# A GRU solved by sweeps: refilling the candidate's bank from ScalarE, and the convergence verdict ahead of the last layer

**Profiler page.** How to read it: one execution, slowest core, us unless ns; L and a number is a source line. 1 busy time by engine, 2 the same in 40 slices (tenths; PEclk the granted TensorE clock), 3 DMA queues, 4 the chain that set the end, 5 groups by cost and what they waited for, 6 DMA issues and landing times.

```text
span 88.1 us, 1912 instructions; the slowest of 8 cores (86.0 to 88.1 us)
## 1 busy us (share of the span) xinstructions
PE 76.4 (87%) x552; PEld 64.8 (74%) x552; DVE 69.9 (79%) x271; ACT 56.7 (64%) x219; POOL 15.8 (18%) x22
## 2 busy tenths in 40 slices
PE   6896277977999999999999999999989999999600
PEld 6884156744686676758999999999979999878400
DVE  0002999999998999999999999999996499969200
ACT  4138072355669999999999999999962397330000
POOL 0002475999300000000000000000003960000000
PEclk9999995555559999999999999999998589999999
DMA  1968100000000000000000000000000000000120
GB/s 35 221 208 282 60 7 0 0 0 0 4 4 0 0 0 0 7 0 4 0 0 0 0 7 0 4 0 0 4 0 7 0 0 0 0 0 0 60 71 0
DMA packets 1343, 2.17 MB, mean 25 GB/s; under 512 B 284, under 2 KB 1204, under 8 KB 1332
## 3 DMA queue, kind: packets, MB, share of 16 engines
q1 hardware_dynamic: 1188, 1.84, 7.3%
q10 hardware_dynamic: 144, 0.20, 0.7%
HBM read 1.78 MB, written 0.26 MB: 23 GB/s over the span
## 4 chain that ended last, share of the span: by engine, by line
PE 54%; DVE 21%; issue 8%; DMA 7%; ACT 2%; SPq 2%; DVEq 0%
PE bank L296 34%; PE bank L401 8%; DVE update L654 7%; DMA ident<-identity 7%; DVE state_round L658 6%; DVE reset_round L650 4%; PE bank L465 4%; PE bank L459 2%; DVE in_high L823 2%; PE bank L407 2%; PE bank L419 1%; PE bank L452 1%; ACT cand L560 1%; PE bank L412 1%; DVE in_full L814 1%
## 5 line engine op out<-in xcount | busy, mean ns | idle before, releaser
L296 PE MATMUL bank<-in_high,ident_round 128*128 128x256 f32 x62 | 21.5, 393 | 3.6 <-DVE in_high L823 3.6
L560 ACT ACTIVATE cand<-bank 128x128 f32<-128x128 f32 x60 | 16.6, 277 | 8.1 <-PE bank L296 7.3
L654 DVE SCALAR_TENSOR_TENSOR update<-z_gate,cand 128x128 f32<-128x128 f32 x64 | 20.9, 327 | 0.8 <-ACT cand L560 0.7
L296 PE MATMUL bank<-state_full,w_rec_sb 128*128 128x128 f32 x112 | 19.4, 296 | 0.2 <-DVE state_full L658 0.2
L557 ACT ACTIVATE z_gate<-bank 128x128 f32<-128x128 f32 x60 | 16.7, 279 | 0.0
L296 PEld LDWEIGHTS bank<-state_full,w_rec_sb 128*128 128x128 f32 x112 | 15.1, 189 | 0.8 <-ACT bank L568 0.3
L296 PEld LDWEIGHTS bank<-in_high,ident_round 128*128 128x128 f32 x62 | 12.6, 227 | 4.3 <-issue 2.8
L658 DVE TENSOR_TENSOR_SCAN state_round<-z_gate,update 128x129 f16<-128x129 f32 x32 | 13.7, 428 | 0.0
L658 DVE TENSOR_TENSOR_SCAN state_full<-z_gate,update 128x129 f32<-128x129 f32 x28 | 11.7, 418 | 0.0
L296 PE MATMUL bank<-reset_full,w_rec_sb 128*128 128x128 f32 x56 | 10.9, 276 | 0.4 <-ACT cand L560 0.4
L296 PE MATMUL bank<-state_round,w_rec_round 128*128 128x128 f16 x64 | 10.7, 250 | 0.5
(11 more groups left out here) (92 smaller groups left out, 118.4 us busy)
## 6 DMA issues: line engine op xcount, KB each, us to landing
moe_w<-w_moe SPq DMA_DIRECT2D x1, 968.0 KB
x_sb<-x_t SPq DMA_DIRECT2D x2, 128.0 KB, 3.1
out_t<-out_sb SPq DMA_DIRECT2D x2, 128.0 KB, 1.7
w_in_sb<-w_in ACTq DMA_DIRECT2D x1, 192.0 KB, 3.4
w_rec_sb<-w_rec SPq DMA_DIRECT2D x1, 192.0 KB, 5.1
ident<-identity SPq DMA_DIRECT2D x1, 64.0 KB, 5.7
small_sb<-small SPq DMA_DIRECT2D x1, 37.5 KB, 3.1
sel_sb<-selectors SPq DMA_DIRECT2D x1, 24.0 KB
```

The costliest lines, as they stand in the source:

```text
L296: return pe.matmul(dst, lhs, rhs, start=start, stop=stop, skip_group_check=True)
L560: return act.activation(row_tokens(cand, b, count), bank_of(H, b, count), ACT.Tanh)
L654: return dve.scalar_tensor_tensor(out=update[:, b:b + count, 1:SLOT], in0=z_gate[:, b:b + count, 1:SLOT], scalar=1.0, in1=by_row(row_token ...
```

**Old kernel.**

| What | before |
|---|---|
| time, median of 3 runs | 90.22 us (89.72 to 90.77) |
| the profiled execution: span of its slowest core | 88.1 us (all cores: 86.0 to 88.1) |
| PE busy | 76.4 us (87%) |
| DVE busy | 69.9 us (79%) |
| ACT busy | 56.7 us (64%) |
| POOL busy | 15.8 us (18%) |
| chain that ended last | PE 54%, DVE 21%, issue 8%, DMA 7%, ACT 2% |

**Computes.**

```python
def step(H, xs):
    xz, xr, xh = xs
    Z = jax.nn.sigmoid(xz + H @ Whz.T + bhz)
    R = jax.nn.sigmoid(xr + H @ Whr.T + bhr)
    H_tilda = jnp.tanh(xh + R * H @ Whh.T + bhh)
    H_new = Z * H + (1.0 - Z) * H_tilda
    Y = H_new @ Whq.T + bhq
    return (H_new, Y)
...
x = x + _L0_cond_ref(x, ...)      # the GRU's Y
x = x + _L1_cond_ref(x, cond_1024, ...)   # shared and routed experts
```

**Patch.** In the fp32 sweeps ACT copies H's input part into the bank, right after the tanh that closes a chunk; PE's two seeds of H for these sweeps, POOL's subtraction and the tensor `in_low` are gone. DVE counts the unchanged elements before `gate_hidden`, PE adds the counts after `out_shared` of chunk 1, and DVE writes the flag between the two `gate_hidden`. The fallback uses products over all 512 columns and the exact fp32 input.

```diff
-        in_low = sb("in_low", [P, GATES, N], F32R)
...
-        count_ps = banks[0][0:1, 0:1]
+        count_ps = routed_ps[1][0][0:1, 0:1]
+        all_rows = [banks[gate * CHUNKS] for gate in range(GATES)]
...
             def seed_of_cand(item):
 
-                if item + B >= ITEMS:
+                if item + B >= FULL_ITEM:
                     return
-                if next_full(item):
-
-                    pe.wait_ge(low_done, CHUNKS)
...
-                seed(H, chunk_of(item), next_full(item))
+                seed(H, chunk_of(item))
...
             def cand_of_item(item):
-                if not opens_chunk(item):
+                if opens_chunk(item):
+                    if is_full(item):
+                        pe.wait_ge(h_seeded, refills(item))
+                else:
...
+            def count(turn):
+
+                if turn == 0:
+                    pe.wait_ge(still_counted, 1)
+                    pe.wait_ge(gelu_done, nth_of_two(0, 1, 1))
+                    pe.matmul(count_ps, still_count[:, :], ones[:, 0:1], start=True, stop=True).then_inc(count_done, 1)
...
                 out_shared(turn, 1)
+                count(turn)
                 out_routed(turn, 0)
...
+            def exact(gate, data):
+
+                add(all_rows[gate][:, :], ident[:, :], in_full[:, gate, :], start=True)
+                return add(by_row(all_rows[gate][:, :]), w_rec_sb[:, gate * P:(gate + 1) * P], data, stop=True)
...
+            def refill_h(item):
+
+                if closes_chunk(item) and next_full(item):
+
+                    act.wait_ge(cand_done, item + 1)
+                    c = chunk_of(item)
+                    act.wait_ge(in_held, GATES - 1)
+                    act.activation(gate_bank[H][c], tokens(in_full[:, H, :], c), ACT.Copy).then_inc(h_seeded, 1)
+
             for item in range(B, ITEMS + 2):
                 if item > B + 1:
                     refill_r(item - 2)
                     act.wait_ge(h_pre, swept(item - 2))
                     candidates((item - 2) % B).then_inc(cand_done, 1)
+                    refill_h(item - 2)
...
+            def settle():
+                dve.wait_ge(count_done, 1)
+                dve.tensor_scalar(settled[:, :], count_ps, P * B * SLOT - 0.5, None, ALU.is_ge).then_inc(settled_known, 1)
...
-                gate_hidden(turn, 0)
-                gate_hidden(turn, 1)
                 if turn == 0:
                     count_still()
+                gate_hidden(turn, 0)
+                if turn == 0:
+                    settle()
+                gate_hidden(turn, 1)
...
-            for c in range(CHUNKS):
-                pool.wait_ge(high_done, GATES if c == 0 else GATES + 2)
-                pool.wait_ge(r_high_done, 1)
-                pool.tensor_tensor(in_low[:, :, c * CN:(c + 1) * CN], in_full[:, :, c * CN:(c + 1) * CN],
-                                   in_high[:, :, c * CN:(c + 1) * CN].bitcast(F32), ALU.subtract).then_inc(low_done, 1)
```

More of the change, by code:

```diff
@@ L170, in gru_moe_program @@
         zeroed, bias_ready, rounded, wide_cond = sem("zeroed"), sem("bias_ready"), sem("rounded"), sem("wide_cond")
-        in_done, in_kept, in_held, high_done, r_high_done, low_done = sem("in_done"), sem("in_kept"), sem("in_held"), sem("high_done"), sem("r_high_done"), sem("low_done")
-        r_seeded, z_seeded = sem("r_seeded"), sem("z_seeded")
+        in_done, in_kept, in_held, high_done, r_high_done = sem("in_done"), sem("in_kept"), sem("in_held"), sem("high_done"), sem("r_high_done")
+        r_seeded, z_seeded, h_seeded = sem("r_seeded"), sem("z_seeded"), sem("h_seeded")
         r_pre, z_pre, h_pre = sem("r_pre"), sem("z_pre"), sem("h_pre")
@@ L296, in add, with seed @@
                 return pe.matmul(dst, lhs, rhs, start=start, stop=stop, skip_group_check=True)
[L298 to L303, removed]
+            def seed(gate, c):
+                add(gate_bank[gate][c], ident_round[:, :], tokens(in_high[:, gate, :], c), start=True)
             def recur(gate, b, data, full, count=1):
@@ L342, in seeds_of_gates @@
                         pe.wait_ge(r_high_done, 1)
-                seed(R, chunk_of(item), False)
-                seed(Z, chunk_of(item), False)
+                seed(R, chunk_of(item))
+                seed(Z, chunk_of(item))
             def seed_of_cand(item):
-                if item + B >= ITEMS:
+                if item + B >= FULL_ITEM:
                     return
-                if next_full(item):
-                    pe.wait_ge(low_done, CHUNKS)
                 if item >= B:
@@ L498, in _ @@
             experts(0)
-            pe.wait_ge(still_counted, 1)
-            pe.wait_ge(hid_r_done, nth_of_two(0, 0, 1))
-            pe.matmul(count_ps, still_count[:, :], ones[:, 0:1], start=True, stop=True).then_inc(count_done, 1)
+            def exact(gate, data):
+                add(all_rows[gate][:, :], ident[:, :], in_full[:, gate, :], start=True)
+                return add(by_row(all_rows[gate][:, :]), w_rec_sb[:, gate * P:(gate + 1) * P], data, stop=True)
             with if_unsettled(pe):
@@ L507, in _ @@
                     take_turn(pe, pe_turn)
-                    for c in range(CHUNKS):
[L509 to L512, removed]
+                    exact(R, state_end[:, :, 0:T])
+                    exact(Z, state_end[:, :, 0:T]).then_inc(act_turn, 1)
                     take_turn(pe, pe_turn)
[L514 to L517, removed]
+                    exact(H, by_row(reset_full[:, :])).then_inc(act_turn, 1)
                 take_turn(pe, pe_turn)
@@ L626, in _ @@
                     take_turn(act, act_turn)
[L627 to L630, removed]
+                    act.activation(r_full[:, :], all_rows[R][:, :], ACT.Sigmoid)
+                    act.activation(z_gate[:, :, 1:SLOT], by_row(all_rows[Z][:, :]), ACT.Sigmoid).then_inc(dve_turn, 1)
                     take_turn(act, act_turn)
-                    for c in range(CHUNKS):
-                        last = candidates(c * CB, CB)
-                    last.then_inc(dve_turn, 1)
+                    act.activation(cand[:, :], all_rows[H][:, :], ACT.Tanh).then_inc(dve_turn, 1)
                 experts(1)
@@ L877, in _ @@
             experts(0)
-            dve.wait_ge(count_done, 1)
-            dve.tensor_scalar(settled[:, :], count_ps, P * B * SLOT - 0.5, None, ALU.is_ge).then_inc(settled_known, 1)
             with if_unsettled(dve):
```

**After the run.** The changed kernel takes 87.25 us (median of 7 runs, 85.89 to 89.73) against 90.22 us (89.72 to 90.77).

The account below looks back on a forecast made before the run. DVE was taken to set the pace in the fp32 sweeps, busy 4.00 of 4.00 us. The terms: 90.2 - 2.7 (subtractions) + 0.4 (split, half clock) + 0.3 (ACT's copy) = 88.2 us, range 86.9 to 89.9 us.

Parts of the forecast that it names:

- the largest term: First sweeps: without POOL's two subtractions, a DVE cast and an update are no longer stretched, 1.45 + 1.27 = 2.7 us less.
- a zero for the end: Last stage: count's product ahead of the output products adds 0.1 us, verdict leaving the end saves 0.1 us; sum 0.
- ACT's copy: Fp32 sweeps: one more ACT copy per chunk just fits, 0 to 0.05 us for some 13 chunks, 0.3 us added.
- 0.4 us off the 2.7 us: First sweeps: POOL's expert-weight split collides as before, only earlier, and TensorE's half clock may last; 0.4 us of gain lost.
- The prediction's way to a slower kernel: Fp32 sweeps: copy delays each R sigmoid 0.38 us, DVE waits; 4.9 us, 92.7 us total; slower by over 1%: 0.09.
- PE's dropped seeds buy nothing in these sweeps: Fp32 sweeps: dropping PE's two candidate-bank seeds per chunk frees PE but shortens nothing DVE waits for; counted 0.

**Why the prediction missed the size.**

The forecast was 88.2 us, 2.0 us faster; the kernel became 4.0 us faster, about 86.2 us, under the 86.9 us at which its range began. The direction and the largest term were right; a zero for the end was the step that failed, and ACT's copy was sized at a quarter of its cost. Without the end, the stages sum to -1.8 us, near the forecast's 2.0, but that is luck: the first sweeps gained 0.9 us more than the 2.3 us (2.7 less 0.4) that it had counted, and the copy cost 1 us more.

- The main cause of the gain is that POOL no longer subtracts remainders in the first sweeps. While POOL subtracts (1.9 us each), a DVE cast took 1.71 us instead of 0.26 and an update 1.55 us instead of 0.28. With the subtractions alone put into the changed kernel, the stretch from DVE's first to its tenth update rose from 10.56 to 13.65 us; with them alone taken from the kernel before, it fell from 13.7 to 11.1 us and the median span from 87.2 to 84.4 us. So they cost 2.6 to 3.1 us, and the prediction's 2.7 us for the two stretched instructions was a good reading. The Trainium skill, page "SBUF — State Buffer", section "Who interferes with whom", says that a DVE instruction with two SBUF inputs contends with a GpSimd instruction that reads SBUF, that casts can contend too, and that whoever issues first makes the other block fully. The traces agree: in the changed kernel with the subtractions put in, both DVE instructions started after the subtraction (12.16 after 11.79, 15.27 after 14.80 us) and ended 0.15 us after its end, and in the kernel before they ended 0.15 us after it as well.
- The prediction took 0.4 us off the 2.7 us for POOL's later split of the weights, which moves forward, and for TensorE's half clock. Nothing had to be taken off: the stage fell by 3.2 us between the two kernels, and the fp16 sweeps behind it, part of them at half clock in both kernels, by 0.1 us. The split's instructions of 0.8 us stretch DVE in both kernels, and where they stand made no loss that the stages show.
- The prediction gave ACT's new copy of H's input part at most 0.05 us a chunk, 0.3 us in all, on the ground that the copy fits into ACT's time. It cost 0.086 us a chunk and 1.27 us in all, with 14 copies; with PE seeding again, the two cores at a clock of 0.94 had 1.772 us a chunk and 26.76 us for the stage, against 1.856 and 28.04 us. The prediction's way to a slower kernel, in which each copy delays the next sigmoid of R by 0.38 us and DVE waits for all of it, had the right mechanism at four times its size: the following sigmoid was delayed by 0.32 us, but DVE waited for only 0.09 us of it (and its total, 90.2 - 2.7 + 0.4 + 4.9, is 92.8 and not 92.7 us). Counting ACT's total time was the wrong test. The right one was the place: the copy stands between a tanh and the sigmoid that DVE's next reset needs, it delays that by 0.32 us, and the slack there was 0.23 us. That PE's dropped seeds buy nothing in these sweeps fits the measurements, as the delay and the slack account for the whole loss, but no kernel dropped them alone.
- The prediction counted 0 for the last stage and the end: 0.1 us more for the count's product, 0.1 us less for the flag. This is the step that failed. The stage became 0.31 us longer, which is the place of the count and the flag (15.36 us with both moved back). And the tail after the last output instruction fell from 4.66 to 2.58 us, of which the prediction had nothing: it looked at the flag, and the tail was PE's branch over the fallback. In the kernel before, that branch took 2.8 to 4.0 us on the eight cores, where ACT's took 0.04 us, and the span ended 0.3 us after it; in the changed kernel it took 0.36 us. It isn't the flag: moved back, the tail stayed at 2.2 to 2.5 us. With only the fallback's code exchanged in the kernel before, with the same instructions executed, the branch took 0.2 to 0.4 us and the tail fell to 2.2 us. With flag and fallback both as before but the rest of the change in place, PE's 28 seeds gone with it, they were 0.36 us and 2.2 to 2.4 us as well.

The terms as the profiles have them: -3.2 (subtractions), +1.27 (ACT's copy), +0.31 (count and flag), -2.1 (tail), and -0.1 each for the start and the fp16 sweeps: -3.9 us, within the interval of 3.5 to 4.6 us. In other kernels without the subtractions the first sweeps took 0.3 to 0.6 us longer than in the changed one, so up to that much of the first term can be scatter.

What PE waits for in the long branch is, by the traces, its code: in all 16 cores with a long branch (of the kernel before and of that without the subtractions) a packet of 16384 bytes of a DMA queue that the profile names "instruction" started while the branch ran, and the branch ended 1.3 to 1.4 us after it had landed; in the 72 cores with a short one this packet started after the branch had ended. That the packet holds the place that PE jumps to is inferred from these times. What stays open is why that code was there in one kernel and not in the other. The branch was long only in the two kernels whose PE program has both 28 seeds more in the sweeps and 12 products more in the fallback, and short as soon as one of the two is gone. So it isn't the distance of the jump alone, as the old fallback without the seeds is jumped over in 0.36 us; where PE's program stands as a whole when it branches fits, but no kernel changed only that.

**What to carry to other kernels.**

Where POOL and DVE run side by side, look in the timeline for single DVE instructions far above their usual duration and put the work that stretches them away or where DVE waits anyway; here two idle-looking POOL instructions cost 3 us. Before an in-order engine gets one more instruction, compare its length with the slack of the very next result that the pacing engine takes, not with the engine's idle share. And cut both traces at the same instructions, the tail behind the last one included, before any cause is named: here the parts meant for the sweeps and for the flag lost 1.6 us, and parts that looked incidental gained 5.2 us. In a tail without busy instructions, look at the sequencers' instructions: a branch of 3.5 us stood there.

**What the runs showed that I had not expected.**

- Code that is never executed changed the time: with a shorter fallback alone, 1912 instructions executed as before, PE's branch over it fell from 2.8 to 4.0 us to 0.2 to 0.4 us, and the tail from 4.66 to 2.2 us (2.2 to 2.4 us on all eight cores).
- On cores with a mean granted clock of 0.75 to 0.80, the fp32 sweeps took 28.26 us with PE seeding and 29.06 us with ACT's copy, against 26.76 and 28.04 us on cores at 0.92 to 0.96: the copy's loss shrinks from 1.27 to 0.80 us there.
